# First-half softmax denominators from ScalarE's accumulator, second-half ones turned by VectorE straight from PSUM in group 0

## The chip, the cores and the metric

One core of a Trainium2 chip runs the whole program. The metric is the device time of one execution in microseconds; the number for a kernel is the median of several runs.

## The reference

A layer of masked cross-attention and then a layer of routed experts, each behind a layer norm and added to its input. Only the attention matters here:

```python
scores = jnp.einsum('bhsd,bhtd->bhst', qh, kh) * scale
mask = jnp.triu(jnp.ones((Sq, Sq), dtype=bool), k=0).at[0, 0].set(False)
scores = jnp.where(mask, -jnp.inf, scores)
probs = jax.nn.softmax(scores, axis=-1)
out = jnp.einsum('bhst,bhtd->bhsd', probs, vh)
```

There are 4 batches, 1024 positions, 16 heads of 32 channels, all in float32. A query sees only keys before it (the first sees itself).

## The kernel before

Three stages follow each other: the projections (to about 296 us), the attention (to about 812 us), then the output projection, the router and the experts. The attention runs `NIT` = 16 iterations, one for each batch and each set of four heads.

The scores are made twice. First in rows of queries, 128 queries by up to 512 keys, to find each query's maximum: TensorE's `chunk` (L1719) fills a bank of PSUM and VectorE's `maximum` (L1483) reads it. The 16 early chunks, c0 to c15, belong to the first half of the queries; they reach the diagonal, so VectorE adds the ban on later keys (`ban`) and takes the maximum in one instruction, which writes the banned scores to a scrap tile. The 32 late chunks, c16 to c47, belong to the second half. A transpose (`turn`, L1732) and ScalarE's `negate` make the maxima into a row that is appended to the queries. Then the scores are made again, turned, 128 keys by up to 512 queries (`score`, L1741), with the negative maxima in them; ScalarE's `exponential` (L1627) writes them to `p_t`, GpSimd's `mask` clears what the diagonal forbids, and TensorE's `values` multiplies them into the output bank `OB`. The denominators are column sums of `p_t`, made by TensorE with a matrix of ones (`sums`, L1776) into the bank `DB`.

An iteration has 12 steps (`STEPS`), 0 to 3 for the first half of the queries, 4 to 11 for the second, two to a group, so six groups, 0 to 5. In each group TensorE first does `full_width`: the chunks of the next iteration, mixed with the scores of the next group's steps, in the order given by `SHARE`; then the values and sums of its own two steps. Chunks, scores and turns share six banks in rotation: each item takes the next bank and waits until the item six places before it has been read, by VectorE (chunk) or ScalarE (score, turn). With s(k,u) for unit u of step k, and s' for the next iteration, the order is:

- group 0: c0 c1 s(2,0) c2 s(2,1) turn c3 c4 c5 s(2,2) s(2,3) s(3,0) s(3,1)
- group 1: c6 s(4,0) c7 c8 s(4,1) c9 s(4,2) c10 s(4,3) c11 s(5,0) s(5,1) s(5,2) c12 c13 s(5,3)
- group 2: c14 c15 s(6,0) c16 s(6,1) c17 s(6,2) s(6,3) c18 s(7,0) c19 s(7,1) s(7,2) c20 c21 s(7,3)
- group 3: turn c22 c23 s(8,0) c24 s(8,1) c25 s(9,0) c26 s(9,1) c27 c28 s(9,2) s(9,3)
- group 4: c29 c30 s(10) c31 c32 s(11,0) s(11,1) c33 c34 s(11,2) c35 c36 c37 c38 c39 s(11,3)
- group 5: c40 s'(0,0) c41 s'(0,1) c42 s'(0,2) c43 c44 c45 s'(0,3) s'(1) c46 c47

In the iteration shown below group 0 starts at 525.45 us, group 1 at 530.40, group 2 at 536.26, group 3 at 541.58, group 4 at 547.06 and group 5 at 552.67.

The sums of steps 4, 5, 7, 9 and 11 are not made one by one: GpSimd's `join` adds them up in `p_sum` (four additions of 4.6 us) and TensorE sums that once. VectorE's `pair_up` (L1473) adds steps 2 and 3 where they overlap, for one sum less. ScalarE's `take` (L1619) copies output and denominators of a half out of PSUM, before step 6 for the first half and before step 2 of the next iteration for the second. VectorE's `invert` (L1460) turns the denominators, takes the reciprocal and spreads it, at the start of group 3 (first half) and of group 1 of the next iteration (second half); GpSimd's `divide` (L1387) multiplies. All engines work in order, and the order is written out by hand.

Of the kernel before, what the change touches and what calls it, by code (L numbers as in the profile page):

```python
# [15 lines left out]
HG = 4  # L16
# [919 lines left out]
def project_attend_route(nc, a, m, keep):  # L936
# [26 lines left out]
    NC = len(CHUNKS)  # L963
    TRIED = [sum(c[3] for c in CHUNKS[:n] if c[4]) for n in range(NC + 1)]
# [10 lines left out]
    FIRST_SUM = {0: 0, 1: min(k for k in range(BASE, NS) if k not in JOINED or k == LAST)}  # L975

    INVERSIONS = {1: 1, 3: 0}
    PAIR = (2, 3)
    PAIR_AT = 1
    TURN_SLOT = 2  # L980

# [26 lines left out]
    with ExitStack() as ctx:  # L1008
# [18 lines left out]
        mx_e = sb("mx_e", [P, HG * ST // 2], F32)  # L1027
        mx_ab = sb("mx_ab", [P, 2, HG * ST // 2], F32)
# [57 lines left out]
        p_pair = put("p_pair", [P, HG, SPAN[PAIR[1]][1]], F32, tried_at)  # L1086
# [54 lines left out]
        paired = sem("paired")  # L1141
# [97 lines left out]
        with nc.Block() as block:  # L1239
            @block.sync  # L1240
            def _(sp):
# [7 lines left out]
                def store(it, half):  # L1249
                    sp.wait_ge(divided, it * 2 + half + 1)  # L1250
                    sp.dma_start(m.o.rearrange("g p (b s) -> b g p s", b=B)[it // NG, it % NG][:, half * CH:(half + 1) * CH],
                                 o_n[:, half]).then_inc(o_stored[half], 16)
# [66 lines left out]
                for it in range(NIT):  # L1319
# [7 lines left out]
                    if it + 2 < NIT:  # L1327
# [4 lines left out]
                        load(sp, it + 2)  # L1332
                    if it > 0:
# [7 lines left out]
                store(NIT - 1, 0)  # L1341
# [5 lines left out]
            def _(pool):  # L1347
# [11 lines left out]
                def mask(it, k):  # L1359

                    e0 = ident[:, 0:1].unsqueeze(1).broadcast_to([P, HG, 1])
                    pool.wait_ge(exp_done, it * UNIT0[NS] + UNIT0[k] + UNITS[k])
                    if STEPS[k][1] == 0:
                        pool.tensor_tensor(pt[:, k % SLOTS_P, :, 0:1], e0, e0, ALU.mult)
# [21 lines left out]

                def divide(it, half):  # L1387
                    pool.wait_ge(spread, it * 2 + half + 1)
                    pool.wait_ge(o_read, (it * 2 + half) * 2 + 2)
                    if it > 0:  # L1390
                        pool.wait_ge(o_stored[half], it * 16)
                    pool.tensor_tensor(o_n[:, half], o_sb[:, half], r_sb[:, half], ALU.mult).then_inc(divided, 1)  # L1392

                for it in range(NIT):
                    for k in DIAG:
                        mask(it, k)
                        if k in (1, 3) and it > 0:
                            divide(it - 1, 0 if k == 1 else 1)
                        if k == 8 and it == NIT - 1:
                            divide(it, 0)  # L1400
# [9 lines left out]
            def _(dve):  # L1410
# [49 lines left out]
                def invert(it, half):  # L1460

                    n = it * 2 + half
                    dve.wait_ge(o_read, n * 2 + 2)
# [509 lines left out]
```

## Time and profile before

| | us |
|---|---|
| median of 3 runs | 1137.85 (1135.37 to 1138.74) |
| profiled execution, its time | 1145.62 |
| profiled execution, its span | 1143.8 |
| TensorE busy | 1092.8 |
| VectorE busy | 879.0 |
| ScalarE busy | 600.0 |
| GpSimd busy | 527.9 |

Busy times are of the profiled execution. A TensorE record begins when the instruction begins and its end is modelled, so the distance between the starts of neighbours says more than the busy time. The time lines merge neighbours of one kind into one row, with their number behind an x; the length of an iteration is seen from one turn of late maxima (L1739) to the next. PE is TensorE, DVE VectorE, ACT ScalarE, POOL GpSimd, SP the engine that issues the transfers.

### The profile page before, as it was taken

Reading aid. Unit: us, or ns where it says so; the run is one execution under the profiler, and the core shown is the slowest. Engines: PE = TensorE matmul, PEld = TensorE weight load, DVE = VectorE, ACT = ScalarE, POOL = GpSimd, SP = SyncE. Lnnn points to the kernel's source line nnn. Section 1 sums busy time; section 2 is a strip of 40 time slices with the busy share of each in tenths; the row PEclk is TensorE's granted clock in tenths of the full one; section 3 lists DMA queues with packets and bytes.
Section 4 is the critical chain, followed back from the end, with each engine's and each line's share of the span. In section 5 each row is a group of like instructions: output and inputs, shape, how many; then the busy total and the mean of one; then the engine's idle time right before and its main releaser. Section 6 shows DMA issues by size and latency. Waiting matters only on the chain.

```text
span 1143.8 us, 27720 instructions
## 1 busy us (share of the span) xinstructions
PE 1092.8 (96%) x10784; PEld 762.2 (67%) x10784; DVE 879.0 (77%) x2229; ACT 600.0 (52%) x1100; POOL 527.9 (46%) x330
## 2 busy tenths in 40 slices
PE   7999999999899999999999999999999997888797
PEld 5788788888565556556656555565688886775454
DVE  6756766676588888888888888886588886668677
ACT  4222223222566666666666666677444435456675
POOL 1000000010478888887788887876466550000234
PEclk9999999999899999999999999999999999998999
DMA  8878896769745566665555566622499886652867
GB/s 290 302 261 280 307 351 231 246 235 295 193 99 119 117 135 149 149 148 112 117 120 118 130 148 149 149 78 75 156 329 301 288 292 201 199 167 58 271 193 251
DMA packets 167616, 223.35 MB, mean 195 GB/s; under 512 B 10688, under 2 KB 95168, under 8 KB 167488
## 3 DMA queue, kind: packets, MB, share of 16 engines
q1 hardware_dynamic: 167488, 221.62, 66.3%
q8 instruction: 84, 1.38, 0.5%
q14 instruction: 44, 0.36, 0.1%
HBM read 143.69 MB, written 77.63 MB: 193 GB/s over the span
## 4 chain that ended last, share of the span: by engine, by line
PE 80%; DVE 9%; DMA 4%; issue 4%; ACT 1%; SPq 1%; DVEq 0%; POOL 0%; ACTq 0%
PE p_bank L1729 12%; PE p_bank L1749 11%; PE p_bank L1768 10%; PE p_bank L1812 7%; PE p_bank L1813 7%; PE p_bank L1814 7%; PE p_bank L868 4%; PE p_bank L1788 4%; DVE tried L1499 3%; PE p_bank L390 2%; PE p_bank L353 2%; PE p_bank L351 2%; PE p_bank L844 2%; PE p_bank L352 2%; PE p_bank L880 2%
## 5 line engine op out<-in xcount | busy, mean ns | idle before, releaser
L1638 ACT ACTIVATE p_t<-p_bank 128x512 f32<-128x512 f32 (+1 forms) x608 | 305.8, 586 | 131.5 <-PE p_bank L1749 129.6
L1499 DVE CUSTOM_DVE_ANT_0 tried<-p_bank,ban 128x512 bf16<-128x512 f32 (+3 forms) x512 | 228.2, 485 | 70.4 <-PE p_bank L1729 70.3
L1729 PE MATMUL p_bank<-k_stack,q_stack 96*128 96x512 f32 (+3 forms) x768 | 235.8, 367 | 1.3 <-ACT p_t L1638 0.9
L1749 PE MATMUL p_bank<-q_stack,k_stack 97*128 97x512 f32 (+3 forms) x768 | 218.0, 355 | 7.1 <-DVE mx_e L1499 4.6
L1385 POOL TENSOR_TENSOR p_sum<-p_sum,p_t 128x2048 f32<-128x2048 f32 x45 | 207.0, 4600 | 3.8 <-ACT p_t L1638 3.8
L1729 PEld LDWEIGHTS p_bank<-k_stack,q_stack 96*128 96x128 f32 x768 | 136.6, 190 | 75.4 <-issue 33.5
L1502 DVE TENSOR_REDUCE mx_ab<-p_bank 128x1 f32<-128x512 f32 x256 | 163.7, 683 | 0.0
L1749 PEld LDWEIGHTS p_bank<-q_stack,k_stack 97*128 97x128 f32 x768 | 132.7, 191 | 37.7 <-DVE mx_e L1499 13.3
L1768 PE MATMUL p_bank<-p_t,v_tile 128*32 128x512 f32 (+3 forms) x1536 | 156.2, 493 | 0.9 <-POOL p_t L1366 0.9
L1370 POOL TENSOR_SCALAR_AFFINE_SELECT p_t<-p_t 128x512 f32<-128x512 f32 x112 | 71.7, 641 | 74.3 <-ACT p_t L1638 74.3
L1353 POOL MEMSET k_stack<- 1x4096 f32 x1 | 3.5, 3517 | 219.8 <-DVE c_lo L1567 219.8
L612 POOL TENSOR_TENSOR kept_o_sum<-kept_o_sum,kept_x_in 128x512 f32<-128x512 f32 x18 | 22.9, 1284 | 169.3 <-ACT kept_o_sum L702 169.2
L759 DVE STREAM_TRANSPOSE y_rows<-kept_wide 128x1024 f32<-128x1024 f32 x64 | 73.5, 1211 | 13.6 <-PE p_bank L880 13.4
L1768 PEld LDWEIGHTS p_bank<-p_t,v_tile 128*32 128x32 f32 x1536 | 40.0, 109 | 60.0 <-issue 42.9
L1385 POOL TENSOR_TENSOR p_sum<-p_t 128x2048 f32<-128x2048 f32 x15 | 69.0, 4603 | 21.5 <-ACT p_t L1638 21.5
L696 ACT COPY kept_wide<-p_bank 128x1024 f32<-128x1024 f32 x60 | 57.3, 1023 | 25.4 <-PE p_bank L868 23.3
L1788 PE MATMUL p_bank<-p_t,ones 128*32 128x128 f32 (+3 forms) x816 | 65.3, 392 | 0.0
L1392 POOL TENSOR_TENSOR o_n<-o_sb,r_sb 128x512 f32<-128x512 f32 x32 | 53.4, 1670 | 9.4 <-DVE r_sb L1470 9.4
L1812 PE MATMUL p_bank<-c_hi,w_hi 128*128 128x512 f32 x128 | 51.6, 403 | 6.2 <-DVE wk_lo L1516 6.2
L1668 ACT CAST q_hi_s<-p_bank 128x512 fp32r<-128x512 f32 x32 | 18.8, 586 | 70.6 <-PE p_bank L1814 70.6
L1570 DVE TENSOR_TENSOR q_lo_s<-p_bank,q_hi_s 128x512 fp32r<-128x512 f32 x32 | 22.0, 690 | 43.6 <-ACT q_hi_s L1668 43.6
L351 PE MATMUL p_bank<-wo_hi,o_hi 128*128 128x512 f32 x128 | 55.3, 432 | 0.0
(139 smaller groups left out, 2084.9 us busy)
## 6 DMA issues: line engine op xcount, KB each, us to landing
q_stack<-q_hi SPq DMA_DIRECT2D x64, 256.0 KB, 6.3
k_stack<-k_hi SPq DMA_DIRECT2D x30, 512.0 KB, 9.8
x_in<-in_x SPq DMA_DIRECT2D x8, 1024.0 KB, 9.7
x_t<-in_x_t SPq DMA_DIRECT2D x8, 1024.0 KB, 9.0
k_hi<-k_hi_s SPq DMA_DIRECT2D x8, 1024.0 KB, 5.5
k_lo<-k_lo_s SPq DMA_DIRECT2D x8, 1024.0 KB, 7.5
v_rows<-v_out SPq DMA_DIRECT2D x8, 1024.0 KB, 7.8
q_hi<-q_hi_s SPq DMA_DIRECT2D x8, 1024.0 KB, 4.2
```

The source lines that it names most:

```text
L351: pe.matmul(bank[:, A + i % 2], oh, wo_hi[:, k], start=(k == 0), stop=False)
L1385: pool.tensor_tensor(p_sum[:, :, CH - w:CH], first, pt[:, k % SLOTS_P, :, 0:w], ALU.add).then_inc(joined, 1)
L1499: dve.tensor_tensor_reduce(scrap, got, ban0[:] if i == 0 else ban[:, CH - w:CH], 1.0, -3e38, ALU.add, ALU.max, to[:, col:col + 1]).then_in ...
L1502: dve.tensor_reduce(to[:, col:col + 1], got, AX.X, ALU.max).then_inc(mx_read, 1)
L1638: act.activation(pt[:, k % SLOTS_P, u * m:(u + 1) * m, 0:w], bank[:, RINGS["score", n][0], 0:m * w].rearrange("p (m w) -> p m w", m=m), AC ...
L1729: pe.matmul(bank[:, to, 0:w], qs[it % SLOTS][0:R, i * P // CH, h, i * P % CH:i * P % CH + P], ks[it % SLOTS][0:R, h, t0:t0 + w], start=Tru ...
L1749: mm = pe.matmul(bank[:, to, h % m * w:(h % m + 1) * w], ks[slot][0:R + 1, h, j * P:(j + 1) * P], qs[slot][0:R + 1, sh, h, CH - w:CH], sta ...
L1768: mm = pe.matmul(bank[h * HD:(h + 1) * HD, OB, c0:c0 + w], vt[it % SLOTS][:, j, h * HD:(h + 1) * HD], pt[:, k % SLOTS_P, h, 0:w], start=(k ...
L1788: mm = pe.matmul(bank[h * HD:(h + 1) * HD, DB, c0:c0 + w], ones[:], of, start=first_sum, stop=(k in (3, NS - 1)), tile_position=(0, h * HD ...
L1812: pe.matmul(out, lh, rh, start=(k == 0), stop=False)
L1813: pe.matmul(out, lh, rl, start=False, stop=False)
L1814: mm = pe.matmul(out, ll, rh, start=False, stop=(k == KD - 1))
```

## The change

From iteration 1 on the first half's denominators are no longer column sums of `p_t`. VectorE's maximum of an early chunk writes the banned scores to a tile in float32 (`kept`, at a place of its own for each chunk) in place of the scrap tile. Once all sixteen early maxima are there, VectorE copies them to `mx_r` in the rounded type that the appended row has, and multiplies by the negative scale (`round_maxima`, after c15 in group 2); the turn of the early maxima waits for the copy. ScalarE then takes the exponential of each kept chunk with that bias and lets its accumulator sum the row (`tally_up`, 16 per iteration, at the places in `TALLY_AFTER`: the first eleven from step 7 on, one iteration ahead, the last five among steps 0 and 1). VectorE takes the reciprocal (`invert_tally`, before c4), GpSimd widens each to 32 columns (`widen_share`, between its masks of steps 2 and 3), TensorE turns that into the bank `DB` by four transposes (`spread_share`, group 1, before c10), ScalarE copies it out (`keep_share`, before the exponentials of step 5) and VectorE multiplies the output bank with it (`multiply`, start of group 2), for which the values of step 4 wait. The first half's sums, `pair_up`, `take`, `invert` and `divide` go; iteration 0 keeps its own, with a sum for each step.

For the second half, ScalarE no longer copies the denominators; VectorE's `invert` turns them straight from `DB`, and it now runs in group 0, between c1 and c2, in place of the start of group 1. GpSimd divides after its mask of step 3 as before. In the mask of step 0 the first column is cleared by a select in place of a product.

Shortened, with the pieces in the order of the file:

```diff
+    INVERT_SLOT, RECIP_SLOT = 2, 4
+    SPREAD_SLOT = 3
+    TALLY_AFTER = {(7, 3): 3, (8, 1): 1, (9, 3): 2, (10, 0): 2, (11, 1): 1, (11, 3): 2, (0, 1): 1, (0, 3): 1, (1, 0): 3}
...
+    def summed_alone(it, k):
+        if k < BASE:
+            return it == 0
+        return it == NIT - 1 or k not in JOINED or k == LAST
...
                 def store(it, half):
-                    sp.wait_ge(divided, it * 2 + half + 1)
+                    if half == 0 and it > 0:
+                        sp.wait_ge(multiplied, it)
+                    else:
+                        sp.wait_ge(divided, half_no(it, half) + 1)
...
                     if it > 0:
-                        store(it - 1, 0)
                         store(it - 1, 1)
...
+                    if it > 0:
+                        store(it, 0)
                     if it + 1 < NIT:
                         place_row(2 * it + 2)
...
+                def widen_share(it):
+                    pool.wait_ge(share_ready, it)
+                    if it > 1:
+                        pool.wait_ge(share_turned, it - 1)
+                    pool.tensor_copy(share_wide[:].rearrange("p i h d -> p h i d"),
+                                     share[:].rearrange("p (h i) -> p h i", i=ST // 2).unsqueeze(3).broadcast_to([P, HG, ST // 2, HD])
+                                     ).then_inc(share_widened, 1)
...
                 def invert(it, half):
-                    dve.wait_ge(o_read, n * 2 + 2)
-                    dve.transpose(d_t[:, half].rearrange("p b c -> p (b c)"), d_sb[:, half]).then_inc(d_turned, 1)
+                    if half == 0:
+                        dve.wait_ge(o_read, reads_of(it, half))
+                    else:
+                        dve.wait_ge(step_done, it * NS + NS)
+                    dve.transpose(d_t[:, half].rearrange("p b c -> p (b c)"),
+                                  d_sb[:, half] if half == 0 else bank[:, DB]).then_inc(d_turned, 1)
...
+                def invert_tally(it):
+                    dve.wait_ge(tallied, it * EARLY)
+                    if it > 1:
+                        dve.wait_ge(share_widened, it - 1)
+                    dve.reciprocal(share[:], tally[:]).then_inc(share_ready, 1)
+
+                def multiply(it):
+                    dve.wait_ge(share_kept, it)
+                    dve.wait_ge(step_done, it * NS + BASE)
+                    if it > 1:
+                        dve.wait_ge(o_stored[0], 16 * it)
+                    dve.tensor_tensor(o_n[:, 0], bank[:, OB], r_sb[:, 0], ALU.mult).then_inc(multiplied, 1)
+
+                def round_maxima(it):
+                    dve.wait_ge(mx_read, it * NC + EARLY)
+                    dve.wait_ge(mx_turned, 2 * it - 1)
+                    dve.tensor_copy(mx_r[:], mx_e[:]).then_inc(rounded, 1)
+                    dve.wait_ge(rounded, it)
+                    if it > 1:
+                        dve.wait_ge(tallied, (it - 1) * EARLY)
+                    dve.tensor_scalar(mx_neg[:], mx_r[:].bitcast(F32), -SCALE, None, ALU.mult).then_inc(neg_ready, 1)
...
+                        if c < EARLY and it > 0:
+                            scrap = kept[:, KEPT_AT[c]:KEPT_AT[c + 1]]
...
-                        if g in INVERSIONS:
-                            half = INVERSIONS[g]
-                            if it - half >= 0:
-                                invert(it - half, half)
-                        if g == PAIR_AT and it < NIT - 1:
-                            pair_up(it)
-                        for n in range(BEFORE[it, g], BEFORE[it, g] + TAKES[it][g]):
+                        if g == 2 and it > 0:
+                            multiply(it)
+                        if g == 3 and it == 0:
+                            invert(0, 0)
+                        if g == 0 and it == NIT - 1:
+                            invert(it - 1, 1)
+                            invert_tally(it)
+                        for at, n in enumerate(range(BEFORE[it, g], BEFORE[it, g] + TAKES[it][g])):
+                            if g == 0 and at == INVERT_SLOT and it > 0:
+                                invert(it - 1, 1)
+                            if g == 0 and at == RECIP_SLOT and it > 0:
+                                invert_tally(it)
                             maximum(n)
...
+                def tally_up(it, c):
+                    h, i = CHUNKS[c][:2]
+                    col = h * (ST // 2) + i
+                    part = kept[:, KEPT_AT[c]:KEPT_AT[c + 1]]
+                    act.wait_ge(neg_ready, it)
+                    if it > 1:
+                        act.wait_ge(share_ready, it - 1)
+                    act.activation(part, part, ACT.Exp, bias=mx_neg[:, col:col + 1], scale=SCALE,
+                                   accum_out=tally[:, col:col + 1]).then_inc(tallied, 1)
+
+                def keep_share(it):
+                    act.wait_ge(share_turned, it)
...
+                    act.copy(r_sb[:, 0], bank[:, DB]).then_inc(share_kept, 1)
...
-                            if k == 6:
+                            if k == 6 and it == 0:
                                 take(it, 0)
+                            if k == 5 and it > 0:
+                                keep_share(it)
...
+                                of = it if k in GROUPS[0] else it + 1
+                                if 0 < of < NIT:
+                                    for _ in range(TALLY_AFTER.get((k, u), 0)):
+                                        tally_up(of, counted[of])
+                                        counted[of] += 1
...
+                def spread_share(it):
+                    pe.wait_ge(share_widened, it)
+                    pe.wait_ge(d_turned, half_no(it - 1, 1) + 1)
+                    for i in range(ST // 2):
+                        mm = pe.transpose(bank[:, DB, i * P:(i + 1) * P],
+                                          share_wide[:, i].rearrange("p h d -> p (h d)"), ident[:])
+                    mm.then_inc(share_turned, 1)
...
+                        if g == 1 and i == SPREAD_SLOT and it > 0:
+                            spread_share(it)
...
+                    elif k == 4:
+                        pe.wait_ge(multiplied, it)
...
-                router.tensor(pe, o_read, 4 * NIT, experts.first_set)
+                pe.wait_ge(d_turned, half_no(NIT - 1, 1) + 1)
+                router.tensor(pe, o_read, reads_of(NIT - 1, 1), experts.first_set)
```

## Rows read from the trace of the kernel before

**Rows 1.** the page's busy line, and its chain that ended last by engine.

```profile
PE 1092.8 (96%) x10784; PEld 762.2 (67%) x10784; DVE 879.0 (77%) x2229; ACT 600.0 (52%) x1100; POOL 527.9 (46%) x330
...
PE 80%; DVE 9%; DMA 4%; issue 4%; ACT 1%; SPq 1%; DVEq 0%; POOL 0%; ACTq 0%
```

**Rows 2.** one iteration: stretch, its length, busy time (instructions) by engine, TensorE clock, DMA.

```profile
526.31:558.88 32.57, 32.24 (x259) 19.31 (x258) 27.85 (x89) 21.76 (x45) 26.78 (x15) 1.00 0.58 131
```

**Rows 3.** time line of TensorE, groups 0 and 1: start, length, instruction, [idle <-releaser].

```profile
527.18 1.00 PE L1749 MATMUL p_bank<-q_stack,k_stack 97*128 97x384 f32 x6
...
529.00 1.04 PE L1788 MATMUL p_bank<-p_t,ones 128*32 128x512 f32 x8
...
529.85 0.40 PE L1768 MATMUL p_bank<-p_t,v_tile 128*32 128x128 f32 x8
...
531.37 0.40 PE L1729 MATMUL p_bank<-k_stack,q_stack 96*128 96x512 f32 x1
...
532.11 0.51 PE L1749 MATMUL p_bank<-q_stack,k_stack 97*128 97x512 f32 x1 [0.33 <-DVE mx_e L1499]
```

**Rows 4.** time line of VectorE, the same groups.

```profile
526.47 0.55 DVE L1499 CUSTOM_DVE_ANT_0 tried<-p_bank,ban 128x384 bf16<-128x384 f32 x1
...
528.65 0.71 DVE L1464 STREAM_TRANSPOSE d_t<-d_sb 128x512 f32<-128x512 f32 x1
...
529.39 0.25 DVE L1466 RECIPROCAL r_t<-d_t 128x16 f32<-128x16 f32 x1
...
530.39 1.18 DVE L1480 TENSOR_TENSOR p_pair<-p_t 128x1024 f32<-128x1024 f32 x1
...
531.49 0.55 DVE L1499 CUSTOM_DVE_ANT_0 tried<-p_bank,ban 128x384 bf16<-128x384 f32 x1
```

**Rows 5.** time line of TensorE behind the attention: four transposes in a row.

```profile
818.88 0.60 PE L371 MATMUL p_bank<-ident,xn 128*128 128x128 f32 x4
```

**Rows 6.** time line of VectorE and TensorE in group 2.

```profile
536.62 0.29 DVE L1499 CUSTOM_DVE_ANT_0 tried<-p_bank,ban 128x128 bf16<-128x128 f32 x1 [1.44 <-PE p_bank L1729]
...
537.19 0.42 DVE L1499 CUSTOM_DVE_ANT_0 tried<-p_bank,ban 128x256 bf16<-128x256 f32 x1
...
537.89 0.39 PE L1749 MATMUL p_bank<-q_stack,k_stack 97*128 97x512 f32 x1
```

**Rows 7.** ScalarE and GpSimd by shape, one iteration: busy us, mean ns | idle before.

```profile
L1638 ACT ACTIVATE p_t<-p_bank 128x512 f32<-128x512 f32 x30 | 16.0, 609 | 7.8 <-PE p_bank L1749 7.7
...
L1638 ACT ACTIVATE p_t<-p_bank 128x384 f32<-128x384 f32 x8 | 3.4, 492 | 0.4 <-PE p_bank L1749 0.4
...
L1392 POOL TENSOR_TENSOR o_n<-o_sb,r_sb 128x512 f32<-128x512 f32 x2 | 3.5, 1728 | 0.4 <-DVE r_sb L1470 0.4
```

**Rows 8.** the same view of the whole run: ScalarE's small instructions.

```profile
L244 ACT COPY kept_x<-xn 128x128 f32<-128x128 f32 x32 | 9.6, 299 | 21.2 <-DVE xn L322 21.2
...
L236 ACT ACTIVATE sd<-ve 128x1 f32<-128x1 f32 x32 | 6.5, 203 | 41.3 <-DVE ve L310 41.3
```

**Rows 9.** time line of ScalarE and TensorE in group 4.

```profile
548.11 2.10 ACT L1638 ACTIVATE p_t<-p_bank 128x512 f32<-128x512 f32 x4 [2.37 <-PE p_bank L1749]
...
549.33 1.26 PE L1729 MATMUL p_bank<-k_stack,q_stack 96*128 96x512 f32 x5
...
550.43 0.45 PE L1749 MATMUL p_bank<-q_stack,k_stack 97*128 97x512 f32 x1
```

**Rows 10.** time line of ScalarE and TensorE in group 5.

```profile
553.31 1.57 ACT L1638 ACTIVATE p_t<-p_bank 128x512 f32<-128x512 f32 x3 [1.80 <-PE p_bank L1749]
...
555.14 0.68 PE L1729 MATMUL p_bank<-k_stack,q_stack 96*128 96x512 f32 x2
```

**Rows 11.** time line of GpSimd: the first join.

```profile
535.83 4.61 POOL L1385 TENSOR_TENSOR p_sum<-p_t 128x2048 f32<-128x2048 f32 x1 [1.39 <-ACT p_t L1638]
```

**Rows 12.** time line behind the last iteration.

```profile
812.09 0.59 ACT L1625 COPY d_sb<-p_bank 128x512 f32<-128x512 f32 x1 [0.27 <-PE p_bank L1788]
...
812.70 0.71 DVE L1464 STREAM_TRANSPOSE d_t<-d_sb 128x512 f32<-128x512 f32 x1 [10.76 <-ACT d_sb L1625]
```

More of the change, by code:

```diff
@@ L963, in project_attend_route @@
     NC = len(CHUNKS)
+    KEPT_AT = [sum(c[3] for c in CHUNKS[:n]) for n in range(EARLY + 1)]
     TRIED = [sum(c[3] for c in CHUNKS[:n] if c[4]) for n in range(NC + 1)]
@@ L974, in project_attend_route, with half_no, reads_of @@
     JOINED = {BASE: 0, **{k: n for n, k in enumerate(JOINS)}}
[L975 to L979, printed above, removed]
+    FIRST_SUM = min(k for k in range(BASE, NS) if k not in JOINED or k == LAST)
     TURN_SLOT = 2
+    INVERT_SLOT, RECIP_SLOT = 2, 4
[5 more added lines that the diff above has]
+        return it == NIT - 1 or k not in JOINED or k == LAST
+    def half_no(it, half):
+        return it + half
+    def reads_of(it, half):
+        return half_no(it, half) + 2
     SHARE = [[2, 1, 3, 0, 0, 0, 0, 0], [1, 2, 1, 1, 1, 0, 0, 2], [2, 1, 1, 0, 1, 1, 0, 2], [2, 0, 1, 0, 1, 1, 2, 0],
@@ L1396, in _ @@
                         mask(it, k)
[L1397 to L1400, printed above, removed]
+                        if k == 1 and it == 1:
+                            divide(0, 0)
+                        if k == 2 and it > 0:
+                            widen_share(it)
+                        if k == 3 and it > 0:
+                            divide(it - 1, 1)
                         if it < NIT - 1:
@@ L1737, in turn @@
                         pe.wait_ge(mx_read, it * NC + EARLY)
+                        if it > 0:
+                            pe.wait_ge(rounded, it)
                     to = reuse("turn", t)
[L1739 removed]
+                    of = mx_l[:] if late else mx_e[:] if it == 0 else mx_r[:].bitcast(F32)
+                    pe.transpose(bank[0:HG * ST // 2, to, 0:P], of, ident[:]).then_inc(mx_turned, 1)
+                def spread_share(it):
[5 more added lines that the diff above has]
+                    mm.then_inc(share_turned, 1)
                 def score(it, k, h):
@@ L1770, in values @@
                                   tile_position=(0, h * HD), skip_group_check=True)
-                    if k in JOINED and k != LAST and it < NIT - 1:
+                    if not summed_alone(it, k):
                         mm.then_inc(step_done, 1)
-                    if k in (3, NS - 1):
+                    elif k in (3, NS - 1):
                         mm.then_inc(values_done, 1)
@@ L1883, in _ @@
                             values(it, k)
-                            if (k == LAST or k not in JOINED) and k != PAIR[0] or it == NIT - 1:
-                                if k == PAIR[1] and it < NIT - 1:
-                                    sums(it, PAIR[0])
+                            if summed_alone(it, k):
                                 sums(it, k)
```

80 lines of the change are left out of this document (47 added, 33 removed).

## The prediction

> **What bounds the kernel now.** I read the page's busy shares first: TensorE is busy 96% of the span, and the chain that ended last is 80% TensorE [rows 1]. The change touches the attention stage alone, so I took one of its sixteen iterations, 526.31 to 558.88 us: 32.57 us, TensorE busy for 32.24 of them at its full clock, VectorE 27.85, ScalarE 21.76, GpSimd 26.78 [rows 2]. That looks like a pure TensorE bound. It isn't quite. A TensorE record covers the time that an instruction is held up, so I looked at the distance between starts. In group 1 a 512-wide chunk starts at 531.37 and the next score only at 532.11, held by VectorE's reading of c6 [rows 3]: 0.74 us where 0.23 is usual. The ring explains it: each chunk or score takes the bank of the item six places before it, so TensorE runs at most six items ahead of VectorE's maxima and ScalarE's exponentials, about 1.4 us of its own work. A long VectorE or ScalarE instruction put between two items is felt by TensorE as soon as it exceeds that. So I price the change by ring places, group by group, in one steady iteration, and then multiply by 14 (iterations 1 to 14).
>
> **What TensorE saves.** Removed are the sums over the first half: widths 512, 128, 128 and 256 (the pair), 1024 columns for four heads. One 512-wide step costs 529.85 - 529.00 = 0.85 us [rows 3], so 1.71 us. VectorE's inversion and pair sum ahead of c6 go too (528.65 to 531.49 on VectorE [rows 4]), which frees group 1 of its stalls: 0.5 us at s(4,2) and, by the same reading, some 0.25 in smaller pieces. Added are four 128x128 transposes in group 1, which as a row took 0.60 us for four with the latency of the last in it [rows 5]; 0.45 on the path. Net so far -2.0 us.
>
> **Group 0: the inversion in its new place.** It runs between c1 and c2. Its three instructions and their waits took 530.39 - 528.65 = 1.74 us [rows 4]; that one transpose now reads PSUM instead of SBUF has no row, and I take the same. c2 then starts at 528.21 instead of 526.47 and is read at about 528.7. s(2,2), six places behind c2, started at 527.18 [rows 3]; it now starts at 528.8: **+1.6 us**. Before, this work lay beside the value and sum matmuls, where TensorE asks nothing of the ring; here it doesn't. Bounds: 1.4 if the three overlap better, 1.9 if a read from PSUM is slower. A reciprocal of 16 columns (about 0.3) before c4 is hidden by the idle VectorE that follows.
>
> **Group 2: multiply and rounding.** VectorE was idle for 1.44 us before c14 [rows 6] because TensorE was busy with values and sums. The multiply can't use that time: it waits for the last values of step 3, so it starts when TensorE starts c14 and ends 0.63 later. After c15 come two 16-column instructions with a wait on each other, some 0.5 us if each costs what the reciprocal of 16 columns does, 0.25 [rows 4]. Together VectorE is about 0.9 us late on c16, which began at 537.19 [rows 6]; s(7,0), six places behind c16, started at 537.89 [rows 6], 0.36 us after c16's end and release. s(7,0), s(7,1) and c21 are held in turn: **+0.7 us** (0.5 to 0.8).
>
> **ScalarE's sixteen tallies.** No row shows an exponential with an accumulator. Lower bound: the pitch of plain exponentials back to back, 0.48 us at 512 (three in 1.57 us, the last 0.61 long [rows 10]); with 0.11 less per 128 columns, 0.37, 0.26 and 0.16. Upper bound: no overlap at all, 0.61 and 0.49 [rows 7] and 0.30 at 128 columns from SBUF [rows 8], plus a separate instruction to read the accumulator at the shortest ScalarE row, 0.20 [rows 8]. Four of each width: 5.1 to 10.6 us per iteration; I take the middle, 7.9 (0.66, 0.55, 0.43, 0.33), since each tally reads a fresh bias and must end before its sum can be read. Three copies of 0.59 us [rows 12] go and one comes. ScalarE would be busy for 21.8 - 1.2 + 7.9 = 28.5 us: it doesn't overflow, but it works in order, so the place counts.
>
> The Trainium skill (ScalarE: Activation LUTs, What ACT_TABLE_LOAD costs) gives an ACTIVATE 186 ns + 0.833 ns per element, 93 ns more with a bias pointer, and 93 ns of overlap back to back. The plain rows agree (613 against 609 ns at 512). By that page the sixteen tallies would be an estimated 7.25 us, and the total below some 2 us smaller.
>
> Group 4: after s(10), which ScalarE took up at 548.11 having idled 2.37 us [rows 9], stand tallies of 384 and 128, 0.88 us, so s(11,0) and s(11,1) are that much late; after s(11,1) one more of 128. c36 and c37 wait for those two exponentials, and s(11,3) waits for that of s(11,2). Before, s(11,2)'s ended at 548.11 + 2.10 = 550.21 and s(11,3) started at 550.43 [rows 9]. Now 548.63 + 0.88 + 0.96 + 0.33 + 0.60 + 0.1 gives 551.5: **+1.1 us** (cheap tallies 0.55, dear ones 1.55).
>
> Group 5: a tally of 384 after s'(0,1) delays the exponential of s'(0,2), the third of the three that ended at 554.88 [rows 10]; c46 stands six places behind and started at 555.14 [rows 10]: **+0.4 us** (0.2 to 0.6). Group 3: the tally after s(8,1) delays s(9,0), for whose bank s(9,3) waits, while the inversion that left this group gives back 0.2: **+0.25 us** net (0 to 0.45).
>
> **What is hidden.** GpSimd's widening copy (nearest row 1.73 us for a multiply of that size [rows 7]) must be done before slot 3 of group 1; by the times above it has about 0.4 to 1 us to spare. The ScalarE copy of the shares stands before step 5's exponentials, so GpSimd's chain of four joins, which started at 535.83 after those [rows 11], starts some 1 us later. Without the other stalls its sum step would be waited for; with TensorE 2 us later in the iteration it is not. On SP's queue the new store waits for the multiply ahead of the next row of maxima; the multiply is done in group 2, that row is made in group 3, so nothing waits.
>
> **The sum.** -2.0 + 1.6 + 0.7 + 0.25 + 1.1 + 0.4 = +2.05 us per iteration, 28.7 for 14. Iteration 0 has the rounding, the tallies and 0.43 us of sums that no longer pair: +2.5. The last iteration loses 2.1 us of sums, but with no chunks it runs at ScalarE's pace, which has tallies, the shares' copy and the weights' cast: 0. Behind it the output projection, which before started while ScalarE had yet to copy the last denominators, now waits until VectorE has read them from PSUM, one 0.71 us transpose [rows 12] and its start: +0.9. Together +32 on the profiled run's 1145.6 us (span 1143.8); the runs' median is 1137.85, so I forecast **1170 us**. All cheap ends together give +0.65 per iteration, 1150; all dear ends +3.3, 1188.
>
> **Rivals.** *TensorE's busy time decides* (faster). If the six banks cover the delays, the removed matmuls come through: 14 x (1.71 - 0.45) + 1.6 - 0.9 = 18 us less, 1120; with half the stalls absorbed, down to 1134. For it speaks the 96%; it decides if the new VectorE and ScalarE pieces stay within some 0.5 us of slack each. Against it: the 0.74 us hold-up by c6 shows that they don't. The Trainium skill (Perfetto Trace Analysis, Identifying the Most-Contended Engine) says to optimize the engine of the highest occupancy first, which is TensorE; the trace agrees on the engine, with 96% against ScalarE's 52%, and by that rule the time would be this rival's. Chance 0.12. *The delays overlap* and about cancel the gain, 1134 to 1141 (same): 0.08. *Partly*, with stalls that swallow one another, 1141 to 1150: 0.10. *ScalarE becomes the bound*: if the tallies cost the dear end and its accumulator read drains the engine, ScalarE has 31.2 us of work plus its waits for scores, and the iteration goes past 36 us: above 1188, 0.05. My forecast, 1150 to 1188: 0.65.
>
> A measurement of this kernel tells about 0.3%, 3.4 us, from no change. Faster 0.12, same 0.08, slower 0.80. Range 1134 to 1188: it leaves out the faster rival and the dearest.
>
> **What would show it.** Right: an iteration of 34 to 35 us between two turns of late maxima; s(2,2) held by VectorE's maximum of c2 for over 1 us; s(7,0) held in group 2; in group 4 c36 and s(11,3) held by ScalarE's exponentials; tallies of 0.3 to 0.8 us; TensorE still shown busy over 90%, with longer gaps between starts. Wrong: an iteration of 31 to 32 us, a score pitch of 0.23 us right through group 0, or ScalarE's tallies at 0.2 us.

## The result, and the profile after

The changed kernel takes **1287.41 us** (median, 1286.08 to 1288.54), the kernel before 1137.04 in the same series: 1.132 times, interval 1.130 to 1.134. The forecast was slower, 1170; the loss is 150 us, not 32. Each experiment below was measured beside the kernel before in a later series, where that took 1141.2 to 1142.6 us; the ratios are to that time.

The page: TensorE's busy share, the clock granted to it in 40 slices, and the chain that ended last by engine.

```profile
PE 1151.7 (90%) x10364; PEld 785.0 (61%) x10364; DVE 914.1 (71%) x2229; ACT 710.3 (55%) x1549; POOL 504.1 (39%) x330
...
PEclk9999999998988899879988888899899999999998
...
PE 70%; DVE 10%; ACT 9%; DMA 5%; issue 4%; SPq 1%; POOL 0%; DVEq 0%; ACTq 0%; POOLq 0%
```

Against [rows 1] TensorE has 420 instructions fewer and is busy longer: its clock is no longer full. The six groups of one iteration, then a part of group 2, then thirteen iterations at once; columns as in [rows 2].

```profile
632.63:638.99 6.36, 4.90 (x35) 2.75 (x32) 4.50 (x16) 3.29 (x8) 1.58 (x3) 0.87 0.45 101
638.99:644.83 5.84, 5.84 (x40) 4.22 (x37) 3.78 (x16) 4.26 (x9) 2.07 (x3) 0.85 1.04 219
644.83:657.78 12.95, 8.98 (x36) 4.00 (x32) 9.00 (x15) 5.96 (x15) 7.89 (x3) 0.74 0.75 179
657.78:663.57 5.79, 5.52 (x44) 3.02 (x41) 3.56 (x12) 5.20 (x13) 3.64 (x3) 0.99 0.01 1
663.57:670.37 6.80, 6.22 (x48) 3.49 (x44) 5.43 (x16) 5.25 (x16) 5.03 (x3) 1.00 0.01 2
670.37:676.24 5.87, 5.65 (x52) 3.54 (x48) 4.54 (x13) 5.26 (x17) 4.93 (x4) 1.00 0.00 0
...
651.00:657.80 6.80, 6.80 (x24) 2.67 (x25) 3.09 (x6) 3.75 (x10) 2.80 (x1) 0.50 0.48 142
...
335.42:891.29 555.87, 473.94 (x2995) 272.24 (x2991) 397.73 (x1144) 379.75 (x963) 327.08 (x196) 0.89 0.44 100
```

An iteration takes 555.87 / 13 = 42.76 us, not 32.57. Groups 3, 4 and 5 are within 0.1 us of what the forecast gave them (5.7, 6.7 and 5.8). Group 2 was to be 6.0 us and takes 12.95. Its time line, on VectorE, GpSimd and TensorE:

```profile
645.02 0.69 DVE L1532 TENSOR_TENSOR o_n<-p_bank,r_sb 128x512 f32<-128x512 f32 x1 [0.61 <-issue]
...
646.30 3.69 DVE L1537 CAST mx_r<-mx_e 128x16 fp32r<-128x16 f32 x1
650.02 0.55 DVE L1541 TENSOR_SCALAR mx_neg<-mx_r 128x16 f32<-128x16 f32 x1
...
645.43 4.52 POOL L1418 TENSOR_TENSOR p_sum<-p_t 128x2048 f32<-128x2048 f32 x1 [1.88 <-ACT p_t L1728]
649.92 0.62 POOL L1403 TENSOR_SCALAR_AFFINE_SELECT p_t<-p_t 128x512 f32<-128x512 f32 x1
...
646.60 0.39 PE L1827 MATMUL p_bank<-k_stack,q_stack 96*128 96x512 f32 x1
650.96 0.76 PE L1858 MATMUL p_bank<-q_stack,k_stack 97*128 97x512 f32 x1 [3.97 <-DVE mx_ab L1563]
```

The rounding of 16 columns takes 3.69 us. It begins while GpSimd's first join runs and ends at 649.99; the join ends at 649.95. c16 can't be read in that time, and s(7,0) waits 3.97 us for it. From 651.0 on TensorE runs at 1.2 GHz (0.50) to the end of the group. So there are two suspects, the rounding and the clock, and the question what makes the rounding long.

### The profile page after: what moved, and what is told of

Its sections match the earlier page's. It is cut to its first block, busy times and chain, and to the rows that moved or that the text cites. A ratio compares the mean times of both kernels' runs of the same rounds, so it can differ in the third digit from the quotient of the medians.

```text
span 1286.0 us, 27580 instructions
## 1 busy us (share of the span) xinstructions
PE 1151.7 (90%) x10364; PEld 785.0 (61%) x10364; DVE 914.1 (71%) x2229; ACT 710.3 (55%) x1549; POOL 504.1 (39%) x330
## 4 chain that ended last, share of the span: by engine, by line
PE 70%; DVE 10%; ACT 9%; DMA 5%; issue 4%; SPq 1%; POOL 0%; DVEq 0%; ACTq 0%; POOLq 0%
PE p_bank L1881 12%; PE p_bank L1858 10%; PE p_bank L1827 7%; PE p_bank L1923 6%; PE p_bank L1924 6%; PE p_bank L1925 6%; ACT p_t L1728 5%; DVE mx_r L1537 4%; ACT kept_scores L1706 3%; PE p_bank L1897 3%; PE p_bank L868 3%; PE p_bank L351 2%; PE p_bank L353 2%; PE p_bank L352 2%; PE p_bank L390 2%
## 5 line engine op out<-in xcount | busy, mean ns | idle before, releaser
L1728 ACT ACTIVATE p_t<-p_bank 128x512 f32<-128x512 f32 (+1 forms) x608 | 316.8, 580 | 185.7 <-PE p_bank L1858 184.2
L1858 PE MATMUL p_bank<-q_stack,k_stack 97*128 97x512 f32 (+3 forms) x768 | 249.2, 391 | 84.4 <-DVE mx_ab L1563 55.3
L1827 PE MATMUL p_bank<-k_stack,q_stack 96*128 96x512 f32 (+3 forms) x768 | 257.0, 390 | 11.7 <-ACT p_t L1728 11.4
L1858 PEld LDWEIGHTS p_bank<-q_stack,k_stack 97*128 97x128 f32 x768 | 147.7, 207 | 133.0 <-DVE mx_ab L1563 61.0
L1827 PEld LDWEIGHTS p_bank<-k_stack,q_stack 96*128 96x128 f32 x768 | 147.8, 204 | 91.5 <-issue 41.8
L1563 DVE CUSTOM_DVE_ANT_0 tried<-p_bank,ban 128x256 bf16<-128x256 f32 (+3 forms) x272 | 126.0, 485 | 98.8 <-PE p_bank L1827 98.6
L1881 PE MATMUL p_bank<-p_t,v_tile 128*32 128x512 f32 (+3 forms) x1536 | 178.6, 565 | 1.0 <-POOL p_t L1399 1.0
L1563 DVE CUSTOM_DVE_ANT_0 kept_scores<-p_bank,ban 128x128 f32<-128x128 f32 (+1 forms) x240 | 107.9, 483 | 63.8 <-PE p_bank L1827 62.7
L1706 ACT ACTIVATE kept_scores<-kept_scores,mx_neg 128x128 f32<-128x128 f32 (+1 forms) x240 | 133.4, 565 | 0.0
L1881 PEld LDWEIGHTS p_bank<-p_t,v_tile 128*32 128x32 f32 x1536 | 43.6, 119 | 76.5 <-issue 55.6
L715 ACT COPY disp_ring<-p_bank 128x1024 f32<-128x1024 f32 (+1 forms) x32 | 37.2, 1173 | 31.3 <-PE p_bank L819 30.6
```

Source lines behind the costliest of these rows:

```text
L1563: dve.tensor_tensor_reduce(scrap, got, ban0[:] if i == 0 else ban[:, CH - w:CH], 1.0, -3e38, ALU.add, ALU.max, to[:, col:col + 1]).then_in ...
L1706: act.activation(part, part, ACT.Exp, bias=mx_neg[:, col:col + 1], scale=SCALE, accum_out=tally[:, col:col + 1]).then_inc(tallied, 1)
L1728: act.activation(pt[:, k % SLOTS_P, u * m:(u + 1) * m, 0:w], bank[:, RINGS["score", n][0], 0:m * w].rearrange("p (m w) -> p m w", m=m), AC ...
L1827: pe.matmul(bank[:, to, 0:w], qs[it % SLOTS][0:R, i * P // CH, h, i * P % CH:i * P % CH + P], ks[it % SLOTS][0:R, h, t0:t0 + w], start=Tru ...
L1858: mm = pe.matmul(bank[:, to, h % m * w:(h % m + 1) * w], ks[slot][0:R + 1, h, j * P:(j + 1) * P], qs[slot][0:R + 1, sh, h, CH - w:CH], sta ...
L1881: mm = pe.matmul(bank[h * HD:(h + 1) * HD, OB, c0:c0 + w], vt[it % SLOTS][:, j, h * HD:(h + 1) * HD], pt[:, k % SLOTS_P, h, 0:w], start=(k ...
```

## The experiments

**The same numbers without the copy.** A reduction over one element rounds too; the negative is made on ScalarE.

```diff
-                    dve.tensor_copy(mx_r[:], mx_e[:]).then_inc(rounded, 1)
-                    dve.wait_ge(rounded, it)
...
-                    dve.tensor_scalar(mx_neg[:], mx_r[:].bitcast(F32), -SCALE, None, ALU.mult).then_inc(neg_ready, 1)
+                    dve.tensor_reduce(mx_r[:], mx_e[:].unsqueeze(2), AX.X, ALU.max).then_inc(rounded, 1)
...
+                    act.activation(mx_neg[:], mx_r[:].bitcast(F32), ACT.Copy, scale=-SCALE).then_inc(neg_ready, 1)
```

> The changed kernel, but VectorE rounds the maxima by a reduction over one element (the same numbers, another instruction), and ScalarE makes the scaled negative ahead of its first tally in place of VectorE. The order of all other work stays. Theory (the rounding copy waited for GpSimd's join to end, because that copy can't run beside a GpSimd instruction): the reduction takes about 0.2 to 0.3 us in place of 3.7, s(7,0) is held for less than 1 us, the granted clock is 1.0 through group 2, the steady iteration is 34.3 to 35.5 us and the time 1165 to 1190, what the prediction's other terms give. Rival A (the conversion to the rounded type is slow in itself): the reduction takes over 3 us as well and the time stays near 1285. Rival B (the stalls of groups 0, 3, 4 and 5 lower TensorE's clock by themselves): the reduction is short, but the granted clock still falls to 0.5 in parts of most iterations and the time is 1210 to 1250.

1192.69 us, 1.045 of the kernel before (1.039 to 1.050): some 95 us less, with two small instructions made another way, and just above the range that I expected. The time lines of VectorE, GpSimd and TensorE, and then the windows of an iteration with the full clock and of groups 0 and 1 of the next:

```profile
595.93 0.17 DVE L1537 TENSOR_REDUCE mx_r<-mx_e 128x16 fp32r<-128x16 f32 x1
...
595.07 4.60 POOL L1418 TENSOR_TENSOR p_sum<-p_t 128x2048 f32<-128x2048 f32 x1 [1.87 <-ACT p_t L1730]
...
587.20 1.10 PE L1862 MATMUL p_bank<-q_stack,k_stack 97*128 97x384 f32 x6 [1.46 <-DVE mx_e L1559]
```

```profile
583.85:589.45 5.60, 4.14 (x36) 2.60 (x32) 4.50 (x16) 3.22 (x8) 0.84 (x2) 1.00 0.32 89
589.45:594.46 5.01, 5.01 (x40) 3.44 (x37) 3.65 (x16) 4.23 (x10) 2.84 (x4) 1.00 1.06 224
594.46:600.38 5.92, 5.92 (x37) 2.89 (x34) 4.83 (x14) 5.46 (x15) 5.32 (x3) 1.00 1.03 216
600.38:606.15 5.77, 5.51 (x44) 2.99 (x40) 3.57 (x12) 5.70 (x16) 5.77 (x3) 1.00 0.90 233
606.15:612.95 6.80, 6.23 (x47) 3.49 (x43) 5.41 (x16) 5.26 (x17) 5.45 (x3) 1.00 0.01 2
612.95:618.84 5.89, 5.67 (x53) 3.54 (x49) 4.53 (x13) 5.28 (x17) 4.93 (x4) 1.00 0.00 1
...
618.84:625.24 6.40, 4.94 (x36) 2.75 (x32) 4.50 (x16) 3.30 (x8) 1.63 (x3) 0.87 0.44 102
625.24:631.03 5.79, 5.79 (x41) 4.21 (x37) 3.78 (x16) 4.26 (x9) 2.04 (x3) 0.85 1.05 221
```

The reduction runs beside the join and takes 0.17 us, so the rounded type isn't slow in itself (rival A falls). An iteration at full clock is 34.99 us; the forecast's sum gives 34.6. Rival B has a part: behind the 1.46 us for which s(2,2) is held the clock falls in nine of the fourteen steady iterations, and those take some 36.5 us (over 38 in two). Together that is 17 of the 51 us; 14 x (34.99 - 32.57) = 34 are the forecast's own terms.

**The joins halved.** Each of GpSimd's joins as two additions.

```diff
-                    pool.tensor_tensor(p_sum[:, :, CH - w:CH], first, pt[:, k % SLOTS_P, :, 0:w], ALU.add).then_inc(joined, 1)
+                    pool.tensor_tensor(p_sum[:, 0:2, CH - w:CH], first[:, 0:2], pt[:, k % SLOTS_P, 0:2, 0:w], ALU.add)
+                    pool.tensor_tensor(p_sum[:, 2:4, CH - w:CH], first[:, 2:4], pt[:, k % SLOTS_P, 2:4, 0:w], ALU.add).then_inc(joined, 1)
```

> The changed kernel with each of GpSimd's four joins as two additions over half the columns, nothing else. Theory (the rounding waits for the GpSimd instruction that runs when it starts): the copy ends when the first half ends, so its median falls from 3.69 us to 2.4 or less, TensorE's hold at s(7,0) falls by as much, and the time falls by 20 to 80 us, the more the clock recovers with it. Rival (the copy is slow in itself, or waits for something on VectorE): 3.69 us stays and the time stays within 5 us of 1287.

1284.06 us, 1.125 of before (1.120 to 1.129): almost nothing gained. The time lines of VectorE and GpSimd say why:

```profile
643.80 1.55 DVE L1538 CAST mx_r<-mx_e 128x16 fp32r<-128x16 f32 x1
645.39 2.25 DVE L1542 TENSOR_SCALAR mx_neg<-mx_r 128x16 f32<-128x16 f32 x1
...
642.95 2.37 POOL L1418 TENSOR_TENSOR p_sum<-p_t 128x1024 f32<-128x1024 f32 x1 [1.87 <-ACT p_t L1729]
645.28 2.33 POOL L1419 TENSOR_TENSOR p_sum<-p_t 128x1024 f32<-128x1024 f32 x1
...
309.96 0.17 DVE L1542 TENSOR_SCALAR mx_neg<-mx_r 128x16 f32<-128x16 f32 x1
...
309.98 0.65 POOL L1403 TENSOR_SCALAR_AFFINE_SELECT p_t<-p_t 128x512 f32<-128x512 f32 x1
```

The copy now ends with the first half (645.35 against 645.32), as the theory has it. My expectation of the time overlooked the multiplication behind it: it comes up when the second half has begun, and now waits for that one (645.39 to 647.64; the half ends at 647.61). Either instruction waits for whichever GpSimd addition is under way. In one iteration, the last two lines, the multiplication happens to start just ahead of GpSimd's mask, when no addition runs, and takes 0.17 us: its price without a wait. In the changed kernel its 0.55 us hold a wait too: it ends at 650.57, and the mask beside it at 650.54.

**The rounding alone.** The kernel before, with the two instructions behind c15, into tiles that nothing reads.

```diff
+                    if c == EARLY - 1 and it > 0:
+                        dve.wait_ge(mx_read, it * NC + EARLY)
+                        dve.tensor_copy(mx_r[:], mx_e[:]).then_inc(rounded, 1)
+                        dve.wait_ge(rounded, it)
+                        dve.tensor_scalar(mx_neg[:], mx_r[:].bitcast(F32), -SCALE, None, ALU.mult).then_inc(neg_ready, 1)
```

> The kernel before with the rounding alone: after c15 VectorE copies the early maxima to a tile of the rounded type and multiplies them by the negative scale, into tiles that nothing reads. Theory (the copy waits for GpSimd's join): the copy takes 2.5 to 3.8 us, chunks and scores behind it are held, the iteration grows by 2.5 to 6 us (the upper end where the clock falls after it) and the time is 1175 to 1230. Rival (the two small instructions cost what the prediction gave them, some 0.5 us, and the loss comes from elsewhere): at most 1147.

1220.51 us, 1.069 (1.063 to 1.074): two small instructions cost the kernel before 79 us. The time lines of VectorE, GpSimd and TensorE, and the window of the group:

```profile
606.98 3.11 DVE L1509 CAST mx_r<-mx_e 128x16 fp32r<-128x16 f32 x1
...
605.51 4.54 POOL L1389 TENSOR_TENSOR p_sum<-p_t 128x2048 f32<-128x2048 f32 x1 [1.39 <-ACT p_t L1647]
...
611.06 0.50 PE L1758 MATMUL p_bank<-q_stack,k_stack 97*128 97x512 f32 x1 [3.32 <-DVE mx_ab L1503]
...
605.93:616.42 10.49, 7.17 (x36) 3.57 (x32) 9.32 (x17) 4.57 (x10) 6.39 (x3) 0.84 1.05 247
```

The copy again ends with the join (610.09 against 610.05), and group 2 is 10.49 us where it was 5.3.

**Work put into the wait.** The changed kernel with 36 throwaway transposes on TensorE ahead of s(7,0).

```diff
+                def fill(it):
+                    pe.wait_ge(share_kept, it)
+                    for j in range(36):
+                        pe.transpose(bank[:, DB, j % 4 * P:(j % 4 + 1) * P], ident[:], ident[:])
...
+                        if g == 2 and i == 4 and it > 0:
+                            fill(it)
```

> The changed kernel, with 36 throwaway transposes into the free bank DB on TensorE in group 2, ahead of s(7,0), where it waits for the rounding: work added, none taken away. Theory (the wait of 4 us costs twice: itself, and then TensorE's clock granted at half for some 7 us of the rest of the group): the granted clock of group 2 stays at or near 1.0, the rounding is as long as before, and the time falls by 20 to 60 us though TensorE does more. Rival (only the wait itself counts and the clock falls for the other stalls): the clock falls all the same and the time stays or rises by up to 15 us.

1267.66 us, 1.112 (1.107 to 1.117): faster with more work, by 20 us, the low end of what I expected. A part of TensorE's time line, then the windows of groups 0 to 2:

```profile
590.05 4.10 PE L1853 MATMUL p_bank<-ident 128*128 128x128 f32 x36
594.22 0.50 PE L1863 MATMUL p_bank<-q_stack,k_stack 97*128 97x512 f32 x1
```

```profile
575.87:583.03 7.16, 5.70 (x36) 3.16 (x32) 4.50 (x16) 3.29 (x8) 2.39 (x4) 0.76 0.49 121
583.03:588.05 5.02, 5.02 (x41) 3.45 (x37) 3.66 (x16) 4.15 (x9) 1.26 (x2) 1.00 1.02 212
588.05:598.04 9.99, 9.92 (x73) 6.88 (x70) 8.86 (x15) 5.49 (x14) 6.17 (x3) 1.00 0.96 230
```

The rounding's median is as long as before, but with TensorE kept busy group 2 runs at full clock: 9.99 us in place of 12.95. So 9.99 - 5.92 = 4.1 us of group 2 are the wait, and the other 12.95 - 9.99 = 3.0 us are the clock behind it. In group 0, where nothing fills the hold, the clock still falls, and the group is longer than in the changed kernel (7.16 us, there 6.36), so the time shows only a part of the 3.0.

**The forecast's other terms.** Three more kernels, each on top of the one before, from the one with the reduction. First the inversion to the end of group 0; then the tallies left out, so that the first half's denominators are missing; then, with all tallies again, two of 384 columns moved.

```diff
-                            if g == 0 and at == INVERT_SLOT and it > 0:
-                                invert(it - 1, 1)
...
+                        if g == 0 and 0 < it < NIT - 1:
+                            invert(it - 1, 1)
```

> The kernel with the rounding by a reduction, and the second half's inversion moved from between c1 and c2 to behind c5, where VectorE idles while TensorE makes values. Theory (the inversion's 1.7 us ahead of c2 hold s(2,2) for 1.5 us and that is also what makes the clock fall in every second iteration): group 0 is 5.0 us in place of 5.6, s(2,2) is not held, the granted clock stays 1.0 in the steady iterations, all iterations are 33.3 to 34.4 us and the time is 1155 to 1172. Rival (the clock falls for the stalls that the tallies make in groups 4 and 5): half clock in as many places as without the move, and over 1175.

```diff
-                    act.activation(part, part, ACT.Exp, bias=mx_neg[:, col:col + 1], scale=SCALE,
-                                   accum_out=tally[:, col:col + 1]).then_inc(tallied, 1)
+                    if c == EARLY - 1:
+                        act.activation(tally[:], mx_neg[:], ACT.Exp).then_inc(tallied, EARLY)
```

> The kernel with the late inversion, but with the sixteen tallies left out (one exponential of 16 columns stands in for them, at the last one's place, so the first half's denominators are not computed). Theory (of the forecast's sum, groups 3, 4 and 5 lose 0.25, 1.1 and 0.4 us to the tallies, and the removed matmuls gain 2 us): the iteration is 1.5 to 2.0 us shorter than with the tallies, 31.5 to 32.4 us, and the time 1125 to 1142, at or under the kernel before. Rival (the loss in those groups comes from elsewhere, such as the float32 scores that VectorE writes or the transposes): at most 0.7 us shorter, 1147 or more.

```diff
-    TALLY_AFTER = {(7, 3): 3, (8, 1): 1, (9, 3): 2, (10, 0): 2, (11, 1): 1, (11, 3): 2, (0, 1): 1, (0, 3): 1, (1, 0): 3}
+    TALLY_AFTER = {(7, 3): 3, (8, 1): 1, (9, 3): 3, (10, 0): 1, (11, 1): 1, (11, 3): 3, (0, 3): 1, (1, 0): 3}
```

> The kernel with the late inversion and two tallies of 384 columns moved to where ScalarE waits for TensorE: one from behind s(10) to ahead of it, one from behind s'(0,1) to behind s(11,3). Theory (it is the place that costs, as the forecast has it): groups 4 and 5 are together 0.4 to 1.0 us shorter than with the late inversion alone, and the time falls by 6 to 14 us. Rival (ScalarE has no room left, its work comes out at the end wherever it stands): no change beyond 3 us.

Lengths of the groups in one iteration, from the first chunk of a group to that of the next; the forecast's terms are put onto the lengths before:

| us | g0 | g1 | g2 | g3 | g4 | g5 | sum | time, ratio to before (interval) |
|---|---|---|---|---|---|---|---|---|
| before | 4.95 | 5.86 | 5.32 | 5.48 | 5.61 | 5.43 | 32.65 | |
| forecast | 5.5 | 4.9 | 6.0 | 5.7 | 6.7 | 5.8 | 34.7 | 1170 |
| reduction | 5.60 | 5.01 | 5.92 | 5.77 | 6.80 | 5.89 | 34.99 | 1192.7, 1.045 (1.039 to 1.050) |
| late inversion | 3.87 | 5.68 | 5.93 | 5.77 | 6.79 | 5.88 | 33.92 | 1163.1, 1.019 (1.017 to 1.021) |
| no tallies | 3.87 | 5.68 | 5.92 | 5.27 | 5.81 | 5.53 | 32.08 | 1133.2, 0.992 (0.990 to 0.995) |
| tallies moved | 3.87 | 5.68 | 5.93 | 5.77 | 6.20 | 5.44 | 32.89 | 1147.2, 1.004 (1.002 to 1.006) |
| chunk moved | 3.87 | 5.68 | 5.70 | 6.06 | 6.21 | 5.47 | 32.99 | 1149.2, 1.007 (1.005 to 1.010) |
| inversion in parts | 3.87 | 5.20 | 5.94 | 5.78 | 6.20 | 5.44 | 32.43 | 1141.3, 1.000 (0.998 to 1.002) |
| multiply early | 3.87 | 4.62 | 6.87 | 5.77 | 6.20 | 5.43 | 32.76 | 1144.9, 1.003 (1.001 to 1.004) |

With the inversion late, as expected, s(2,2) is not held, the granted clock is 1.00 in all six groups, and group 0 shows the saving of its sums bare: 4.95 - 3.87 = 1.08 us. I had expected some 5.0 us for the group. In group 1 the inversion costs 0.67 us: it ends after c6 is there. Two rows of that kernel's windows, groups 0 and 1:

```profile
600.75:604.62 3.87, 3.87 (x35) 2.57 (x31) 3.40 (x14) 3.20 (x8) 0.81 (x2) 1.00 0.04 6
604.62:610.30 5.68, 5.29 (x40) 3.45 (x36) 4.64 (x19) 4.36 (x10) 2.88 (x4) 1.00 1.03 238
```

Without the tallies the iteration is 1.84 us shorter (0.50, 0.98 and 0.35 in groups 3, 4 and 5), and the time is 0.8% under that of the kernel before. Two tallies moved bring 1.03 us back while ScalarE is as busy as before (29.24 and 29.35 us of the iteration), so in groups 4 and 5 it is the place that costs.

**Three attempts at a version that beats both.** One chunk from group 2 to group 3, on top of the moved tallies:

```diff
-    ... [2, 1, 1, 0, 1, 1, 0, 2], [2, 0, 1, 0, 1, 1, 2, 0],
+    ... [2, 1, 1, 0, 1, 1, 0, 1], [2, 0, 1, 0, 1, 1, 2, 1],
```

> The kernel with the moved tallies, and with one late chunk (c21) moved from group 2 to group 3. Theory (group 2 is bound by VectorE, which has the multiply and eight chunks there, while it idles over 3 us in group 3): group 2 is 0.4 to 0.7 us shorter, group 3 longer by the chunk's 0.24 us of TensorE that group 2 loses, and the time falls by 3 to 7 us against the moved tallies alone. Rival (group 3 grows by as much, as ScalarE or the banks hold it): within 2 us.

The rival holds: group 2 gains 0.23 us and group 3 loses 0.29. Next, without that chunk's move, the inversion in three parts:

```diff
                                 invert_tally(it)
+                                invert(it - 1, 1, (0,))
+                            if g == 1 and at == 3 and it > 0:
+                                invert(it - 1, 1, (2,))
...
-                            invert(it - 1, 1)
+                            invert(it - 1, 1, (1,))
```

> The kernel with the moved tallies, with the second half's inversion in three parts: the turning ahead of c4, the reciprocal behind c5, the spreading ahead of c9, so that c6 to c8 don't wait for all three. Theory (in group 1 the inversion ahead of c6 holds s(4,2) and what follows for 0.4 to 0.7 us): group 1 is 5.0 to 5.3 us in place of 5.7, group 0 no longer than 4.2, the iteration 32.2 to 32.6 us against 32.57 before, and the time 0.995 to 1.003 of the kernel before. Rival (VectorE has no idle time left from c0 to c13, so the same work comes out at the end of group 1 wherever it stands): group 1 stays at 5.7 us and the ratio at 1.004.

As expected: group 1 is 5.20 us, and the kernel is level with the one before, the best version found. Last, on top of it, the multiply ahead of c12, with TensorE's values of steps 2 and 3 ahead of the group's last two chunks:

```diff
+                            if g == 1 and at == 6 and it > 0:
+                                multiply(it)
...
+                        if g == 1 and i == 2 * HG - 1:
+                            own_steps(it, GROUPS[g])
```

> The kernel with the inversion in three parts, with the multiply moved from the start of group 2 to ahead of c12, and for it TensorE's values of steps 2 and 3 moved ahead of c12, c13 and s(5,3). Theory (the multiply costs group 2 its 0.6 us because VectorE idles for the last values of step 3 and then is late on c14 to c21): groups 1 and 2 are together 0.4 to 0.7 us shorter, the iteration 31.7 to 32.1 us, and the time 0.990 to 0.996 of the kernel before. Rival (the wait only moves: VectorE idles as long ahead of c12, or TensorE waits for c12 and c13): the iteration stays at 32.4 us and the ratio at 1.000.

The rival holds, and the iteration even grows by 0.33 us. On VectorE's time line the multiply's wait only moves, and is longer than the 0.61 us of the changed kernel:

```profile
634.29 0.69 DVE L1538 TENSOR_TENSOR o_n<-p_bank,r_sb 128x512 f32<-128x512 f32 x1 [1.30 <-issue]
```

## Why the prediction was wrong

The direction was right and the place was named, but the size missed, by one step and by what follows from it. The direction was not luck: without the failed step, in the kernel with the reduction, the time is still 1.045 times that of before.

**The step that failed** is group 2: "two 16-column instructions with a wait on each other, some 0.5 us if each costs what the reciprocal of 16 columns does, 0.25 [rows 4]". They cost 3.69 + 0.55. The multiplication took 0.17 us where it did not wait and the reduction 0.17 us, so the price by size was not too low; what stood in no term was the wait for GpSimd. I gave the price no upper end from another row, though the trace showed what was running beside them. A far nearer estimate stood in my own rows: the first join starts at 535.83 and takes 4.61 us [rows 11], so it ends at 540.44; c15 has been read at 537.19 [rows 6]; 3.25 us are left, and the rounding alone took 3.11. The trace of before also holds a sign that one of the two engines can hold up the other: a GpSimd instruction is longer beside one of VectorE. Its divisions on GpSimd (min/median/max ns), and a long one on the time line, beside the pair sum that starts at 530.39 on VectorE [rows 4]:

```profile
L1392 POOL TENSOR_TENSOR o_n<-o_sb,r_sb x32: 1268/1294/2169, 329.4 to 814.6; 128x512 f32<-128x512 f32 x32
...
530.55 2.16 POOL L1392 TENSOR_TENSOR o_n<-o_sb,r_sb 128x512 f32<-128x512 f32 x1 [0.42 <-DVE r_sb L1470]
```

In [rows 7] the two kinds, some 1.3 and 2.2 us, stand as one mean of 1.73, and I used it as the nearest row for the widening copy without asking why its two instructions differ.

The Trainium skill (SBUF — State Buffer, Who interferes with whom) states it as a rule: VectorE's copy, cast and tensor_scalar can take the pair of ports that it shares with GpSimd, the one that starts first keeps it to its end while the other is fully blocked, and tensor_reduce never takes it on trn2. The traces agree: cast and tensor_scalar ended within 0.04 us of the addition that was under way, and the reduction took 0.17 us beside one. By that rule the rounding would have been an estimated 3.25 us in the forecast.

**What follows from it** and was in no term: the clock. In the kernel before it was granted in full through the steady iterations, as in these thirteen, and I took that as given:

```profile
329.99:753.48 423.49, 419.18 (x3358) 251.16 (x3354) 362.04 (x1144) 283.84 (x572) 348.11 (x196) 1.00 0.58 131
```

In the changed kernel a hold of 4 us on TensorE in group 2, and often the one of 1.46 us in group 0, is followed by a stretch at 1.2 GHz.

**The loss, put together.** An iteration is 42.76 - 32.57 = 10.2 us longer. 34.99 - 32.57 = 2.4 are what the forecast summed, 4.1 are the wait (the filled kernel), and the 3.7 left over I put down to the clock; the filled kernel shows 3.0 of them in group 2. Times 14: 34, 57 and 52 us, 143 of 150; iteration 0 is 6 us longer, not 2.5. The stretch behind the last turn of late maxima took 357 us before, 353 in the changed kernel and 351 to 357 in the profiled executions of the others, so the forecast's 0.9 us for it can't be told from chance.

**The other steps**, against the kernel with the reduction at full clock:
- TensorE's saving: group 1 was to be 4.9 us and is 5.01. The four transposes are 0.36 on the path, not 0.45.
- Group 0: +1.6 for s(2,2) behind c2; moving the inversion away gives back 5.60 - 3.87 = 1.73. The group is 5.60, not 5.5. The transpose from PSUM took 0.71 us, as the one from SBUF.
- Group 2 without the copies: 5.92, not 6.0. With the rounding at 0.17 us, the multiply seems to make most of the +0.7 that I shared between the two; no run has the group without it.
- Groups 3 and 4: 5.77 and 6.80, for 5.7 and 6.7. The 0.2 that I gave back for the inversion that left group 3 is there: 5.48 to 5.27 without tallies.
- Group 5: 5.89, for 5.8.
- The tallies: dearer than the 7.9 us that I took, the middle between a cheap and a dear end. (The dear end adds up to some 10.4 us from its rows, with 256 columns set between the neighbours, not 10.6.) The groups of their line in the changed kernel, by shape (busy us, mean ns | idle before), and one pitch from ScalarE's time line:

```profile
L1706 ACT ACTIVATION_READ_ACCUMULATOR kept_scores<-kept_scores,mx_neg 128x1 f32 x240 | 48.9, 204 | 0.0
L1706 ACT ACTIVATE kept_scores<-kept_scores,mx_neg 128x512 f32<-128x512 f32 x60 | 43.6, 739 | 0.0
...
L1706 ACT ACTIVATE kept_scores<-kept_scores,mx_neg 128x128 f32<-128x128 f32 x60 | 24.0, 400 | 0.0
```

```profile
662.11 0.76 ACT L1706 ACTIVATE kept_scores<-kept_scores,mx_neg 128x512 f32<-128x512 f32 x1
662.72 0.24 ACT L1706 ACTIVATION_READ_ACCUMULATOR kept_scores<-kept_scores,mx_neg 128x1 f32 x1
662.82 0.75 ACT L1706 ACTIVATE kept_scores<-kept_scores,mx_neg 128x512 f32<-128x512 f32 x1
```

From one tally of 512 to the next it is 0.71 us; a separate instruction reads the accumulator, and it overlaps with both neighbours. Two in a row of the other widths stand 0.40, 0.49 and 0.60 apart in the kernel with the reduction: four of each make 8.8 us an iteration. The 7.25 us that the prediction estimated from the Trainium skill (ScalarE: Activation LUTs, What ACT_TABLE_LOAD costs) are too low for these tallies; the measured 8.8 decide. ScalarE was busy for 29.1 us of an iteration there, where I gave 28.5.

**The rivals.** TensorE's busy time decides nowhere here, and comes nearest without the tallies: 1133.2 us, the upper end of that rival, by a kernel that leaves a part of the work out. The 96% that spoke for it is of matmul records; the next engine was VectorE with 77% [rows 1], not ScalarE with 52%. ScalarE as the bound gave a time on the right side of 1188 for the wrong reason: it is busy 29.2 of 43.6 us. No rival of mine had VectorE waiting for GpSimd.

What stays open: why the clock falls behind the hold of group 0 in some iterations of the kernel with the reduction and not in others; and the 0.2 us by which group 4 is longer than before with no tallies in it.

## What to carry to other kernels

Price a small instruction by what runs beside it, not by its size: before adding a copy, cast or multiplication from SBUF to SBUF on VectorE, look up what GpSimd is doing at that moment and how much of it is left, and take a reduction or another engine where it is busy. Where a group of equal instructions has a mean well above its median, find out what the long ones stood beside. And where a step holds TensorE for microseconds, add to the wait what the lower clock costs behind it.

## What the runs showed of the hardware that I had not expected

In the changed kernel an instruction of 16 columns took up to 3.71 us, fifteen times the reciprocal of the same size, with no engine shown as its releaser: the wait lies inside its own record. The same rounding by a reduction took 0.17 us. And the changed kernel got 20 us faster by 36 useless transposes per iteration. What a lower clock costs is seen in the kernel with the reduction: an iteration with one stretch of 3.4 us at 1.2 GHz was 1.6 us longer than one without (36.55 against 34.98).
